# Attention score banks: a ring of four and two becomes three and three, and score quads become pairs

### Which function is being tuned?

```python
x = L0_attn_x                                  # (8, 512, 128)
xn = _layernorm(x, axis=-1)
x = x + _L0_attn_ref(xn, ...) + _L0_ffn_ref(xn, ...)
...
def _L0_attn_ref(x, w_qkv, w_proj, b_proj):
    N_HEADS, HEAD_DIM, SCALE = 16, 8, 8 ** (-0.5)
    qkv = (x @ w_qkv).reshape(b, s, 3, N_HEADS, HEAD_DIM)
    q, k, v = jnp.moveaxis(qkv, 2, 0)
    scores = jnp.einsum('bqhd,bkhd->bhqk', q, k) * SCALE
    attn = jax.nn.softmax(scores, axis=-1)
    out = jnp.einsum('bhqk,bkhd->bqhd', attn, v).reshape(b, s, d)
    return out @ w_proj + b_proj
```

### Which lines change?

The eight PSUM banks are divided anew, three for shifted scores and three for the maxima's products. `score` takes a pair of units instead of four and stands ahead of each shifted pair; it waits once, for the bank of its second unit. `shifted` waits once for its first pair. 128 does not divide by three, so `readers` works out how far back the last user of a bank lies. VectorE's and ScalarE's orders of work are the same.

```diff
@@ -820,7 +820,7 @@
     attT = sb("attT", [P, NTOK])
 
     banks = ctx.enter_context(nc.psum_tensor("banks1", [P, 8, NTOK], F32))
-    E_RING, S_RING = 2, 4
+    E_RING, S_RING = 3, 3
     e_bank = [banks[:, i, :] for i in range(E_RING)]
     s_bank = [banks[:, E_RING + i, :] for i in range(S_RING)]
     o_bank, misc = banks[:, 6, :], banks[:, 7, :]
@@ -847,9 +847,11 @@
 
         return ((2 * par + o) * UNITS + u) % ring
 
-    def readers(ring, b, o, u):
-
-        return (2 * b + o) * UNITS + u - ring + 1
+    def readers(ring, par, o, b, u):
+
+        at = (2 * par + o) * UNITS + u
+        back = ring if at >= ring else at + 4 * UNITS - max(i for i in range(4 * UNITS) if i % ring == at % ring)
+        return (2 * b + o) * UNITS + (u - back + 1)
 
     def rounds(eng, first, octet, last):
 
@@ -1053,16 +1055,15 @@
 
                 return 16 * n * (b // 2 + 1) if isinstance(b, int) else 8 * n * (b - par + 2)
 
-            def score(b, par, o, s):
-
-                if s == 0:
+            def score(b, par, o, s, js):
+
+                if s == 0 and js[0] == 0:
                     pe.wait_ge(lead_loaded[par][o], loads(LEADS, b, par))
                 quad, t = o * OCT // QUAD + s // NT, s % NT
-                for j in range(QUAD):
+                ge(pe, s_free, readers(S_RING, par, o, b, s * QUAD + js[-1]))
+                for j in js:
                     u = s * QUAD + j
                     g = slice(j * RG, (j + 1) * RG)
-                    if j in (0, QUAD - 1):
-                        ge(pe, s_free, readers(S_RING, b, o, max(u, s * QUAD + QUAD - 2)))
                     mm(s_bank[slot(S_RING, par, o, u)], ql[g, par, quad, t * P:(t + 1) * P], kl[g, par, quad, :]).then_inc(s_full, 1)
 
             def shifted(b, par, o, s, js):
@@ -1071,9 +1072,12 @@
                     pe.wait_ge(stack_loaded[par][o], loads(LOADS, b, par))
                     pe.wait_ge(m_loaded[o], 16 * (b + 1))
                 t = s % NT
+                if js[0] == 0:
+                    ge(pe, exp_done, readers(E_RING, par, o, b, s * QUAD + 1))
                 for j in js:
                     h = o * OCT + s // NT * QUAD + j
-                    ge(pe, exp_done, readers(E_RING, b, o, s * QUAD + j))
+                    if j > 1:
+                        ge(pe, exp_done, readers(E_RING, par, o, b, s * QUAD + j))
                     mm(e_bank[slot(E_RING, par, o, s * QUAD + j)], ks[0:ROWS + 2, par, h, t * P:(t + 1) * P], qs[0:ROWS + 2, par, h, :]).then_inc(e_full, 1)
 
             def values(b, par, o, s):
@@ -1124,18 +1128,19 @@
             def first():
                 transpose_maxima(0, 0, mt_free, 0)
                 for s in range(LEAD):
-                    score(0, 0, 1, s)
+                    for js in ((0, 1), (2, 3)):
+                        score(0, 0, 1, s, js)
 
             def octet(b, pb, o, more1, more2):
                 begin = isinstance(b, int) and b == 0 and o == 0
                 n = 2 * b + o
                 for s in range(STEPS):
-                    if s < STEPS - LEAD:
-                        if more1:
-                            score(b + o, (pb + o) % 2, 1 - o, s + LEAD)
-                    elif more2:
-                        score(b + 1, 1 - pb, o, s + LEAD - STEPS)
                     for js in ((0, 1), (2, 3)):
+                        if s < STEPS - LEAD:
+                            if more1:
+                                score(b + o, (pb + o) % 2, 1 - o, s + LEAD, js)
+                        elif more2:
+                            score(b + 1, 1 - pb, o, s + LEAD - STEPS, js)
                         shifted(b, pb, o, s, js)
 
                         if js[0] == 0:
```

### Where does the old version spend its time?

How to read it: one execution, slowest core, us unless ns; L and a number is a source line. 1 busy time by engine, 2 the same in 40 slices (tenths; PEclk the granted TensorE clock), 3 DMA queues, 4 the chain that set the end, 5 groups by cost and what they waited for, 6 DMA issues and landing times. The chain is left out here.

```text
span 1056.5 us, 16753 instructions
## 1 busy us (share of the span) xinstructions
PE 869.3 (82%) x4904; PEld 482.8 (46%) x4904; DVE 823.3 (78%) x1880; ACT 680.4 (64%) x1473; POOL 415.1 (39%) x349
## 2 busy tenths in 40 slices
PE   3899999998599999998999999859897986978502
PEld 1677777775222222222222222126665875866401
DVE  6676666768888888888888888338869979987896
ACT  4788778875167777777777777746353776675220
POOL 4487878777250000000000000000177750778885
PEclk9799999999789999999999999969998998998855
DMA  4554542272263434332332330000012432554223
GB/s 151 116 115 116 116 111 75 59 145 72 91 169 63 83 62 80 65 81 64 72 66 66 67 67 2 1 19 1 6 48 81 113 109 52 114 100 75 33 26 98
DMA packets 98386, 80.57 MB, mean 76 GB/s; under 512 B 9650, under 2 KB 94720, under 8 KB 98048
## 3 DMA queue, kind: packets, MB, share of 16 engines
q1 hardware_dynamic: 87040, 71.17, 28.0%
q0 software_dynamic: 11264, 8.43, 4.6%
HBM read 46.13 MB, written 32.85 MB: 75 GB/s over the span
## 5 line engine op out<-in xcount | busy, mean ns | idle before, releaser
L1009 ACT ACTIVATE probs<-banks 128x512 f32<-128x512 f32 x512 | 278.3, 598 | 111.8 <-PE banks L1050 111.7
L931 DVE TENSOR_REDUCE mx<-banks 128x1 f32<-128x512 f32 x480 | 298.1, 682 | 58.1 <-PE banks L1050 57.3
L1050 PE MATMUL banks<-qs,ks 74*128 74x512 bf16 x512 | 166.8, 389 | 14.4 <-ACT probs L1009 4.8
L1433 POOL DMA_INDIRECT x_all<-ys,index x64 | 119.7, 1870 | 63.9 <-DMA ys<-yg 39.0
L566 ACT ACTIVATE w<-banks,C 128x128 f32<-128x128 f32 x384 | 109.6, 374 | 50.5 <-PE banks L646 46.3
L1050 PE MATMUL banks<-probs,vw 128*32 128x512 f32 x1024 | 137.1, 608 | 4.6 <-ACT oT L1015 2.2
L1050 PEld LDWEIGHTS banks<-qs,ks 74*128 74x128 bf16 x512 | 37.1, 96 | 177.7 <-ACT probs L1009 165.6
L900 POOL COPY vw<-v_all 128x512 f32<-128x512 f32 (+1 forms) x8 | 4.9, 611 | 283.5 <-PE banks L1050 280.4
L1418 POOL DMA_INDIRECT xs<-rows,index x64 | 74.6, 1166 | 82.4 <-DVE gate_hi L1547 63.6
L334 POOL TENSOR_TENSOR w<-w 128x512 f32<-128x512 f32 x64 | 81.9, 1280 | 53.8 <-ACT w L566 44.9
L1948 PE MATMUL banks<-w,hid 128*128 (+1 forms) x616 | 80.7, 287 | 21.8 <-ACT hid L1821 21.7
(11 more groups left out here) (240 smaller groups left out, 1656.0 us busy)
## 6 DMA issues: line engine op xcount, KB each, us to landing
ks<-qk_parts SPq DMA_DIRECT2D x48, 192.0 KB
qs<-qk_parts SPq DMA_DIRECT2D x144, 64.0 KB
leading<-lead SPq DMA_DIRECT2D x64, 128.0 KB, 2.4
lead<-leading SPq DMA_DIRECT2D x32, 256.0 KB, 3.0
qk_parts<-lead SPq DMA_DIRECT2D x48, 128.0 KB, 2.4
xs<-zrow SPq DMA_DIRECT2D x10, 580.5 KB, 7.6
xg<-xs SPq DMA_DIRECT2D x22, 258.0 KB, 3.5
ys<-yg SPq DMA_DIRECT2D x22, 256.0 KB, 2.3
```

Source lines behind the costliest of these rows:

```text
L931: v.tensor_reduce(mx[:, o, at:at + 1], s_bank[slot(S_RING, par, o, u)], AX.X, ALU.max).then_inc(s_free, 1)
L1009: act.activation(probs[:, s % 2, j, :], e_bank[slot(E_RING, par, o, s * QUAD + j)], ACT.Exp, scale=SCALE).then_inc(exp_done, 1)
L1050: return nc.tensor.matmul(out, lhsT, rhs, start=start, stop=stop)
L1433: pool.indirect_dma_start(x_all[:, i * P:(i + 1) * P], None, ys[h][:, :], bass.IndirectOffsetOnAxis(index[:, h, c, k:k + 1], 0), compute_o ...
```

### How long did it take before?

| | |
|---|---|
| median of 3 runs | 1060.21 us (1059.63 to 1060.72) |
| profiled execution | 1058.19 us, span 1056.5 us |
| TensorE busy | 869.3 us, 82% |
| VectorE busy | 823.3 us, 78% |
| ScalarE busy | 680.4 us, 64% |
| exponentials, L1009 | 512 of 598 ns |
| maxima, L931 | 480 of 682 ns |
| granted TensorE clock, 400 to 680 us | 1.00 |

### Faster or slower?

The edit cost 1.6% of the run time.

| | before | after |
|---|---|---|
| median, us | 1060.47 (4 runs, 1059.63 to 1063.61) | 1079.2 (4 runs, 1075.49 to 1083.14) |
| ratio (not simply that of the medians, which is 1.0177) | | 1.0161, 95% interval 1.0124 to 1.0198 |
| profiled execution, us | 1058.19, span 1056.5 | 1082.81, span 1081.1 |
| mean granted TensorE clock of the profiled execution | 0.934 | 0.922 |

The change costs 18.7 us by the medians. The four runs after lie at two places, 1075.5 us (two runs, mean granted clock 0.927) and 1083 us (two runs, 0.922 and 0.920).

The account below looks back on a forecast made before the run. TensorE's order of work, looping through three score banks at full clock, was taken as the bound: octets of 25.3 us against 25.1 gave +3 us over 16, bank wraps some 3 more, hence 1065 us, range 1048 to 1081.

Parts of the forecast that it names:

- The change acts in a stage that runs at full clock: Attention stage, read from 300 to 620 us: TensorE's clock is full there, and its order of work sets the pace.
- The loop through three score banks: Ordinary attention steps: 1.86 us between pairs of scores plus 1.17 to the next step's first, 3.03 against 2.94 before.
- Steps with transposes: Attention steps that also hold transposes: they gain, taking 3.15 us against 3.34 before.
- VectorE's normalizing: Per octet of eight attention steps: 0.54 us of VectorE work against 0.4 of slack, adding some 0.4 us.
- the sum: Octet of eight steps: 24.9 us, with normalizing 25.3 against 25.1 before; +3 us over 16 octets.
- The wrap of the bank numbers: At each wrap of the batch pairs a bank returns after two units, not three: some 3 us more.
- The way to the other side: VectorE runs ahead of the bank loop, ordinary steps fall to 2.72 us; half gives 1045 us; chance of faster 0.31.

### Why the forecast had the direction and not the size

The main cause of the measured outcome is TensorE's clock, which the forecast held constant. At 280 us, between two stages, it falls to half in both kernels. Before, it comes back 17 us later, 1.6 us behind the first values product; with the scores in pairs it stays at half for 61 us in the profiled execution, through eight steps and more of 4.87 us each. The eight take 39.94 us where they took 24.70, 15.2 of the 24.6 us between the two profiled spans, and the step behind them adds 1.9. The kernel before with the paired order in its opening and first octet alone, 8 of 128 steps, and everything else untouched, took 1076.16 us against 1060.26 beside it, with 58 us at half clock and the same 39.9 us for the eight steps. That is 15.9 us for a change whose full-clock price there is 1 to 2 us, by an estimate of 0.15 to 0.2 us a step (with pairs and the old banks everywhere, 16 steps at full clock took 52.7 us against 50.4). So the larger part of the 18.7 us comes from a clock that did not return. How large it is differs from run to run: of the four runs behind the median two took 1083 us and two 1075.5, and only one of the slower pair was profiled. Of the 15 us that the faster two lost, the steps at full clock would explain 6.5.

Point by point:

- "The change acts in a stage that runs at full clock": this is the step that failed. It was read from windows behind 300 us, where the granted clock is 1.00 or nearly so. The page before already had a dip ahead of them, with the stage's opening and its first step in it. Its length turned out to depend on the order of the work.
- The loop through three score banks, 3.03 us a step: right, measured 3.02. With each reduction over half the columns the step fell to 2.93 us and no further, so the bank loop sets it, with the exponentials only 0.09 us behind.
- Steps with transposes, 3.15 us: right, to the hundredth.
- VectorE's normalizing was to cost 0.4 us an octet: it cost nothing. Steps that hold it take 3.02 or 3.15 us as their like do, and VectorE still waits 0.54 us for TensorE behind it.
- A term was missing: ScalarE's copy of the output bank, 0.60 us, twice an octet. The values product behind it now finds it unfinished, and those steps take 3.45 us, before 3.14. With the copy moved ahead of the second pair of exponentials they fell to 3.03 us and the same 16 steps from 51.34 us to 49.61. This is 1.7 us a batch of two octets that the sum left out, against 0.8 that it had too much for normalizing. The sum gave 0.4 us a batch, and 1.0 to 1.1 was measured (50.35 to 51.34, and 50.38 to 51.51).
- The wrap of the bank numbers, forecast at 3 us: it is seen (a step of 3.42 us where 3.03 is usual, with a shifted pair that waits 0.33 us for ScalarE at 412.25, and some 35 us earlier scores that wait 0.93 us for VectorE where 0.25 is usual) and comes, by an estimate from 0.4 us and 0.2 at three wraps, to some 2 us. The scores' wait is mostly hidden in a step that the copy makes long anyway: 3.62 to 3.71 us where 3.45 is usual. With the copy moved that step still takes 3.62, where its like take 3.03.
- The way to the other side, steps at TensorE's own 2.72 us and half of that gain for 1045 us (below the stated range of 1048 to 1081): only at the end of the stage, in and just ahead of the last octet, where no scores are left to make, did steps get shorter, 2.61 us where they were 2.88, some 2 us in all.

Full-clock steps together gave 6.5 us in the profiled pair, where the forecast had 5 or 6 for the whole. That these agree is in part luck: the missing copy, the normalizing that cost nothing, the smaller wrap and the shorter last octet offset each other. Nine steps at half clock gave 17 of the other 18. At full clock the paired order alone, with the old banks, cost 2.3 us in 16 steps (50.4 to 52.7), and the new division of the banks gave back 1.2 to 1.4 of them. The measured 1079.2 us was inside the range of 1048 to 1081, near its upper end, but by a mechanism that the range wasn't drawn for.

What makes the clock come back is not settled. Filler matmuls of full height and width in the opening, so that TensorE was busy from 288 us on without a gap, left it at half until 330.0 us (1081.54 us in all). Scores in fours in the first octet of the changed kernel shortened the stretch to 31 us in the profiled run (1077.31 us), but another run of that kernel took 1179.28 us at a mean clock of 0.831. The kernel before isn't safe from it either: one of 13 runs took 1070.67 us at 0.925, the others 1058.08 to 1061.88 at 0.931 to 0.943, and one of 7 later ones 1070.6 us at 0.924. Only this is shown: with pairs in the first octet the long stretch came in every profile taken (44 to 150 us in six kernels, one profile each), with fours and the old banks it was 17 us. Whether it is the order itself that keeps the clock down, or some other trait of these openings, no run tells.

The Trainium skill, in "TensorE: Matmul & The Clock Gate", section "What's actually happening", says that "the default state is throttled, and activity releases the throttle". The fall at 280 us, with TensorE busy 1.56 of the 4 us up to there, agrees. The return doesn't follow it here: TensorE was recorded busy for 45.00 of 45.00 us at granted clock 0.50, and the measurement decides. The same page of the Trainium skill, section "The mechanism" of its part on packing small matmuls, has a weight load overlap running matmuls only if its row group differs. The trace bears this out in part only. The weights of a shifted matmul, 74 rows, load 0.32 us after the scores start, whether those are one, two or four. But the single score sits in rows 96 to 127, which the 74 rows don't touch, so the rule alone doesn't explain the 0.32 us there. And in the kernel before both loads of a shifted pair, which have the same rows, are done 0.11 us after the first begins, while the first matmul, from 426.03 on, takes 0.39 us. There the measurement decides:

```profile
426.03 0.11 PEld L1050 LDWEIGHTS banks<-qs,ks 74*128 74x128 bf16 x2 [0.23 <-issue]
```

### What carries over to other kernels?

Read the granted clock at the seams between stages, not only inside them: a reordering that is worth a tenth of a microsecond a step can be outweighed by how long TensorE stays at half clock where the stage begins. A change of order that is to be judged by its steady state should be compared by steps at full clock (here 50.4 against 51.3 to 51.5 us for 16) apart from the total, and the total repeated, as the stretch varies from run to run. And when one wait is removed from a loop, list every engine's extra work in it: here a 0.60 us copy on ScalarE, hidden until then in part, became the longest wait of two steps in eight.

### What did the runs show of the hardware that was not expected?

- TensorE can be recorded busy without a gap and stay at half clock: 45 us in the changed kernel, 36 us with pairs in the first octet alone, 119.5 of 120 us with the copy moved. A step of the same work took 4.87 us then and 3.02 us at full clock, a factor of 1.6 and not 2. In part the waits for other engines are taken up by it; but TensorE's own work, 2.72 us a step at full clock by estimate, did not double either: from one block of scores to the shifted pair behind it is 0.54 us then and 0.32 at full clock.
- The time at half clock varies between executions of one kernel: with the copy moved, 11 runs spread over 78 us (1063.41 to 1141.85), and the mean granted clock fell from 0.929 to 0.854 with them.
- Scores that take 32 rows hold up a following matmul of 74 rows for 0.32 us from their start whether there are one, two or four of them, so splitting four into two pairs adds, by estimate, another 0.32 us of TensorE to each step.
